# Splitting expert weights during the first attention, and a new matmul order in the first routing

## The chip, the cores and the metric

The program runs on one core of a Trainium2 chip (eight cores in two dies; the other seven are idle). The core has five engines, each with its own in-order queue: TensorE (PE, its weight loads are shown as PEld), VectorE (DVE), ScalarE (ACT), GpSimd (POOL) and SyncE (SP, which issues most DMAs). They meet only through semaphores. The metric is the time of one execution on the device, in microseconds; lower is better.

## What is computed

Two transformer layers over 16 sequences of 256 tokens with 256 features, each layer a cross attention to 77 context rows and a mixture of experts. The change touches the first layer and the start of the second:

```python
x = x + L0_xattn(layernorm(x), ctx, ...)   # 16 heads of 16, q and k normalised per head
x = x + L0_ffn(layernorm(x), router, w13, w2)
#   router_logits = x @ router (8 experts), top 2, softmax over the two
#   gate, up = split(x_sorted @ w13[e]); out = (silu(gate) * up) @ w2[e]; scatter-add with weights
x = x + L1_xattn(layernorm(x), ctx, Wq, bq, Wk, bk, Wv, bv, Wo, bo)
x = x + L1_ffn(layernorm(x), ...)          # 32 experts, top 4, and a shared expert
```

## The kernel before

The 4096 tokens are NT = 32 tiles of 128. The phases follow each other, with a barrier of all engines between them: `qkv_phase` (0 to 114 us), `attention0_phase` (to 384 us), `route0_phase` (to 486 us), `moe0_phase` (to about 880 us), then `attention1_phase`, `route1_phase`, `moe1_phase`, `sum_phase`.

*First attention.* The work is a pipeline of half-steps u = 0 to 74. A tile has two head groups, so tile t's scores are made in half-steps 2t and 2t+1 (NU = 64 in all), and its later stages lie a fixed number of half-steps behind. Each engine runs a function `half(u)`, and the order of the statements in it is the order of its queue. The parts that matter here, in the order in which each engine has them:
- PE: scores of u (L713), transposes of the probabilities of u-1 (L724), products with v of u-2 (L741), then for even u (called E below) the transposes at L750 and L759 and the router matmul L775, for odd u (O) the output projection L767 and the transposes L786.
- DVE: maximum (L615) and subtraction (L620) of u. In O then reciprocal, normalisation (L629, L633), the residual sum x1 (L649) and its moments (L138, L143). In E the layer norm's `apply` (L153) for the tile t with u = 8+2t, and then the top 8 of the router logits (L656, L462 to L467).
- ACT: copy prT (L670) of u-1, Exp (L675) of u, then in E oT (L689), in O the raw copy L682 and xnT (L696).
- POOL runs two half-steps ahead in its counting. In even u: every second tile `kblk` (L583, two operations) and the copy of v (L589), then q_s (L592) and xb (L599). In odd u = 9+2t: `ln.invert` (L116, L118), from which DVE's `apply` of half-step 8+2t takes its factor.

The expert weights w13 (8 experts, 16384 columns of 128 partitions, 8.4 MB) are loaded by SP at the start of this phase.

*First routing.* `Router.vector` is one chain on DVE: one-hot masks (L889, L894), counts from PE (L904 on), slots, `begun` (L939), then 64 pairs of one-hot rows (L946, L948), each of which PE adds to the token table (L856). DVE may be eight pairs ahead. Beside it `KeysValues` prepares keys and values of the second attention: folds of weight matrices (L1003 to L1024), 12 key matmul groups (L1049; banks alternate) and 8 value groups (L1061 and L1064; a single bank). `Split` splits w13 for a more exact product: ACT rounds a chunk of 1024 columns into `w13_low` (L1099), POOL subtracts it from the weights (L1110), ACT rounds the weights in place (L1104); 16 chunks, one for each of ACT's first 16 key or value events. `w13_low` lies where the queries lay, so it can't be written before the attention has ended.

Names in the trace: `w` is whatever lies in the weights' memory, `psum` any bank, `kv` the keys and values.

## Time and profile before

| | us |
|---|---|
| median of 3 runs | 1625.63 (1623.92 to 1628.16) |
| the profiled execution | 1629.08 |
| its span in the trace | 1627.2 |
| first attention | 115 to 384 |
| first routing | 384 to 486 |

Over the whole span PE is busy 86%, DVE 52%, ACT 32%, POOL 40%; the mean granted TensorE clock is 0.904 of the full one. The page lists by slices how busy each engine was; a table of stretches gives the same for any interval; a timeline lists the instructions of an engine in order, with the idle time before each in brackets and whoever ended it. PE records of 32-bit matmuls come in two for each instruction, so x4 there means two matmuls.

### The profile page before, as it was taken

Reading aid. Unit: us, or ns where it says so; the run is one execution under the profiler, and the core shown is the slowest. Engines: PE = TensorE matmul, PEld = TensorE weight load, DVE = VectorE, ACT = ScalarE, POOL = GpSimd, SP = SyncE. Lnnn points to the kernel's source line nnn. Section 1 sums busy time; section 2 is a strip of 40 time slices with the busy share of each in tenths; the row PEclk is TensorE's granted clock in tenths of the full one; section 3 lists DMA queues with packets and bytes.
Section 4 is the critical chain, followed back from the end, with each engine's and each line's share of the span. In section 5 each row is a group of like instructions: output and inputs, shape, how many; then the busy total and the mean of one; then the engine's idle time right before and its main releaser. Section 6 shows DMA issues by size and latency. Waiting matters only on the chain. (4 is left out here: it accounts for less than half of the span.)

```text
span 1627.2 us, 28768 instructions
## 1 busy us (share of the span) xinstructions
PE 1402.8 (86%) x7581; PEld 1062.9 (65%) x7583; DVE 849.2 (52%) x2251; ACT 522.7 (32%) x1082; POOL 650.7 (40%) x809
## 2 busy tenths in 40 slices
PE   7968999997789999999994787778599999989960
PEld 4646777774337888888883666634378888854540
DVE  4854888876832332222233677689723333335543
ACT  1544555554512222222221222321033333311100
POOL 1212444433502111111103666333265555517776
PEclk9988999997659999999997778889899999999985
DMA  2216111111103111111114844211165555755543
GB/s 85 65 45 277 50 50 57 58 52 34 42 0 110 49 50 50 52 52 52 51 40 140 276 126 129 91 62 33 44 232 161 162 161 162 144 130 173 160 149 116
DMA packets 106241, 161.43 MB, mean 99 GB/s; under 512 B 16067, under 2 KB 86340, under 8 KB 103878
## 3 DMA queue, kind: packets, MB, share of 16 engines
q1 hardware_dynamic: 81654, 92.84, 16.7%
q0 software_dynamic: 20352, 55.60, 12.9%
q10 hardware_dynamic: 4176, 12.27, 2.2%
q8 instruction: 28, 0.46, 0.1%
q14 instruction: 31, 0.25, 0.1%
HBM read 107.70 MB, written 52.96 MB: 99 GB/s over the span
## 5 line engine op out<-in xcount | busy, mean ns | idle before, releaser
L1860 POOL DMA_INDIRECT m_xg<-t_xn,token x160 | 151.3, 946 | 102.6 <-PE psum L1952 68.4
L2024 POOL DMA_INDIRECT su_yg<-t_y,slot x128 | 125.0, 977 | 69.6 <-issue 34.4
L1964 PE MATMUL psum<-gu,m_xT 128*128 x640 | 152.4, 381 | 0.0
L1216 POOL DMA_INDIRECT m_xg<-t_xn,token x54 | 51.3, 950 | 242.2 <-PE psum L1303 206.4
L1338 PE MATMUL psum<-w,m_hT 128*128 x576 | 136.3, 380 | 0.8 <-ACT m_hT L1257 0.8
L1276 DVE TENSOR_TENSOR m_h<-psum,m_h 128x512 f32<-128x512 f32 x72 | 49.8, 692 | 163.9 <-ACT m_h L1251 163.9
L1964 PEld LDWEIGHTS psum<-gu,m_xT 128*128 128x128 f32 x640 | 116.2, 192 | 12.7
L1317 PE MATMUL psum<-w,m_xT_high 128*128 x288 | 120.6, 419 | 0.0
L1923 DVE TENSOR_TENSOR m_h<-psum,m_sg 128x256 f32<-128x256 f32 x80 | 34.0, 425 | 159.7 <-ACT m_sg L1902 159.7
L1317 PE MATMUL psum<-w_low,m_xT_high 128*128 x288 | 114.3, 397 | 0.0
L1317 PE MATMUL psum<-w,m_xT_low 128*128 x288 | 114.1, 396 | 0.0
L1338 PEld LDWEIGHTS psum<-w,m_hT 128*128 128x128 f32 x576 | 103.8, 190 | 12.4 <-issue 1.2
L670 ACT ACTIVATE at_prT<-psum 77x1024 f32<-77x1024 f32 x64 | 65.3, 1020 | 103.6 <-PE psum L724 103.6
L713 PE MATMUL psum<-at_kblk,at_q_s 128*128 128x308 f32 x256 | 82.1, 444 | 14.6 <-POOL at_q_s L592 8.7
L1251 ACT ACTIVATE m_h<-psum 128x512 f32<-128x512 f32 x72 | 43.0, 597 | 152.8 <-PE psum L1317 152.8
L1434 POOL DMA_INDIRECT at_yg<-t_y,slot x64 | 65.0, 1016 | 54.5 <-POOLq L96 38.9
L1985 PE MATMUL psum<-dn,m_hT 128*128 x320 | 82.6, 381 | 1.7 <-DVE m_y L1931 1.2
L1257 ACT ACTIVATE m_hT<-psum 128x512 f32<-128x512 f32 x72 | 43.0, 597 | 114.0 <-PE psum L1338 114.0
L1645 PE MATMUL psum<-xn4T,sg_w 128*128 128x512 f32 x128 | 66.5, 645 | 14.8 <-DMA sd_w<-in_sd 9.1
L1655 PE MATMUL psum<-sd_w,sh_h 128*128 128x256 f32 x256 | 66.8, 408 | 10.2 <-DVE su_kept L1710 10.2
L946 DVE TENSOR_SCALAR r_at_lo<-iota,r_lo 128x128 f16<-128x128 f16 x192 | 66.8, 348 | 16.6 <-PE psum L856 16.6
L1895 ACT ACTIVATE m_xT<-psum 128x512 f32<-128x512 f32 x80 | 47.8, 597 | 76.8 <-PE psum L1952 76.2
(277 smaller groups left out, 3082.9 us busy)
## 6 DMA issues: line engine op xcount, KB each, us to landing
t_y<-m_y SPq DMA_DIRECT2D x80, 256.0 KB, 2.2
w<-in_w SPq DMA_DIRECT2D x8, 1024.0 KB
t_x<-at_x SPq DMA_DIRECT2D x64, 128.0 KB, 1.9
gu<-in_gu ACTq DMA_DIRECT2D x8, 1024.0 KB
t_y<-top_v SPq DMA_DIRECT2D x36, 128.0 KB, 1.7
t_y<-top_i SPq DMA_DIRECT2D x36, 128.0 KB, 1.7
w<-in_x SPq DMA_DIRECT2D x16, 256.0 KB, 2.7
at_x_in<-in_x SPq DMA_DIRECT2D x32, 128.0 KB
```

Source lines behind the costliest of these rows:

```text
L670: act.activation(prT[p][0:LK, :].rearrange("p (a k) -> p a k", a=2), ps_tp[0:LK, :, :], ACT.Copy)\
L713: last = pe.matmul(ps_s[:, a, 0:HW], q_s[p][:, gr * P:(gr + 1) * P], kblk[b.mod(2)][:, (2 * gr + a) * HW:(2 * gr + a + 1) * HW], start=Tru ...
L946: dve.tensor_scalar(self.at_lo[i][:, :], g.iota16[:, 0:P], self.lo[:, bass.ds(c.n, 1)], None, ALU.is_equal)
L1317: last = pe.matmul(ps_gu[p][:, half, :], x[p][:, tile], w[:, at], start=(c == 0 and w is w13_high and x is xT_high), stop=(c == DC - 1 and ...
L1338: last = pe.matmul(ps_y[:, 0:D], hT[:, c * P:(c + 1) * P], g.w2[:, bass.ds(ex * (MC * D) + c * D, D)], start=(c == 0), stop=(c == MC - 1))
L1434: pool.indirect_dma_start(out=yg[k][p][:, :], out_offset=None, in_=g.y0, in_offset=bass.IndirectOffsetOnAxis(ap=g.slot[:, at:at + 1], axis ...
L1645: last = pe.matmul(ps[:, :], w[:, d * MS + m * P:d * MS + (m + 1) * P], g.xn4T[:, bass.ds(block.n * 512 + (d * NTOK + self.t0 * P), 512)], ...
L1655: last = pe.matmul(self.ps_y[:, 0:D], self.h[4 * t.div(4).mod(2) + m][:, q * P:(q + 1) * P], g.sd_w[:, m * D:(m + 1) * D], start=(m == 0), ...
L1860: pool.indirect_dma_start(out=xg[p][:, k * D:(k + 1) * D], out_offset=None, in_=g.xn4, in_offset=bass.IndirectOffsetOnAxis(ap=g.token[:, a ...
L1964: last = pe.matmul(ps_gu[p][:, k * 2 * M1:(k + 1) * 2 * M1], xT[p][:, at:at + P], g.gu[:, bass.ds(ex[k] * (DC * 2 * M1) + c * 2 * M1, 2 * ...
L1985: last = pe.matmul(ps_y[p][:, k * D:(k + 1) * D], hT[j.mod(HELD)][:, k * P:(k + 1) * P], g.dn[:, bass.ds(ex[k] * D, D)], start=True, stop= ...
L2024: pool.indirect_dma_start(out=yg[p][k][:, :], out_offset=None, in_=g.y1, in_offset=bass.IndirectOffsetOnAxis(ap=g.slot[:, at:at + 1], axis ...
```

## The change

- The split of w13 moves into the first attention, in 64 chunks of 256 columns. In half-step u ACT rounds chunk u-8 into one of four buffers `low` (this comes last in ACT's half-step), POOL subtracts chunk u-9, ACT stores the result of chunk u-10 to DRAM by a DMA and rounds the weights of that chunk in place. POOL's subtraction stands behind q_s and ahead of xb and `ln.invert`. The routing then loads the low parts, 8.4 MB, from DRAM by eight DMAs on SP's queue; the class `Split` is gone.
- In the routing, PE makes the counts first, then the folds, then opens the table, and puts one key or value group behind every three table matmuls. Keys were before the table. The softmax over the top two (`weights` on DVE, Exp on ACT) moves from the end to the start.
- The value bias is no longer added by a matmul with ones in each value group (L1061), but is copied once by DMA into a 78th row of v1; the second attention's probabilities get a row of ones (a memset at its start) and its matmul contracts over 78 rows.

```diff
@@ -529,6 +532,16 @@
             s = u.shift(-skew)
             return s.div(2) if s.mod(2) == 0 and s.within(NU) else None
 
+        T_HIGH, T_LOW, T_ROUND = 8, 9, 10
+
+        def chunk_at(u, skew):
+
+            i = u.shift(-skew)
+            return i if i.within(CHUNKS) else None
+
+        def chunk(i):
+            return g.w13[:, bass.ds(i.n * CHUNK, CHUNK)]
...
             for e in range(E0):
-                sp.dma_start(g.w13[:, e * n:(e + 1) * n], g.ins["w13"][:, e * n:(e + 1) * n]).then_inc(s_next, 16)
+                sp.dma_start(g.w13[:, e * n:(e + 1) * n], g.ins["w13"][:, e * n:(e + 1) * n]).then_inc(s_w13, 16)
...
@@ -563,7 +576,9 @@
             for p in range(2):
                 sp.wait_ge(x1_st[p], NT // 2 * 16)
                 sp.wait_ge(xn_st[p], NT // 2 * 16)
-            sp.wait_ge(s_next, (12 + E0) * 16)
+            sp.wait_ge(s_next, 12 * 16)
+            for st in low_st:
+                sp.wait_ge(st, CHUNKS // 4 * 16)
...
@@ -590,6 +605,10 @@
 
                     wait_alone(pool, s_mm, t.shift(-1).n * 2, passed[1])
                     pool.tensor_copy(q_s[p][:, :], g.qT_all[:, bass.ds(t.n * D, D)]).then_inc(q_ready, 1)
+                i = chunk_at(u, T_LOW)
+                if i is not None:
+                    pool.wait_ge(w_high, i.n + 1)
+                    pool.tensor_tensor(low[i.mod(4)][:, :], chunk(i), low[i.mod(4)][:, :], ALU.subtract).then_inc(w_low, 1)
...
+                i = chunk_at(u, T_ROUND)
+                if i is not None:
+                    act.wait_ge(w_low, i.n + 1)
+                    act.dma_start(g.w13_low_d[:, bass.ds(i.n * CHUNK, CHUNK)], low[i.mod(4)][:, :].bitcast(F32))\
+                        .then_inc(low_st[i.mod(4)], 16)
+                    act.activation(chunk(i).bitcast(F32R), chunk(i), ACT.Copy).then_inc(w_round, 1)
+                i = chunk_at(u, T_HIGH)
+                if i is not None:
+                    if i.loop is None and i.off == 0:
+                        act.wait_ge(s_w13, E0 * 16)
+
+                    wait(act, low_st[i.mod(4)], i.div(4).n * 16)
+                    act.activation(low[i.mod(4)][:, :], chunk(i), ACT.Copy).then_inc(w_high, 1)
...
@@ -897,6 +933,7 @@
             dve.tensor_tensor(halves[0], onehot[:, :, 0, :], onehot[:, :, 1, :], ALU.add)
             link(dve.tensor_tensor(halves[1], onehot[:, :, 2, :], onehot[:, :, 3, :], ALU.add))
             dve.tensor_tensor(mask, halves[0], halves[1], ALU.add).then_inc(self.s_mask, 1)
+        weights(dve, link)
         dve.wait_ge(self.s_count, 1)
...
 
         dve.wait_ge(self.s_expert, 1)
         link(dve.tensor_scalar(g.expert[0:1, 0:NS], self.ps_pos[0:1, 0, 0:NS], -1.0, None, ALU.add))
-        weights(dve, link)
         dve.wait_ge(self.s_pair, NT * K + 1)
...
         wait(pe, self.v_out, i)
         for a in range(2):
             out = self.bank_v[0:LK, a * D:(a + 1) * D]
-            pe.matmul(out, g.ones[0:1, 0:LK], self.vb[0:1, :], start=True, stop=False)
             for c in range(DC):
                 at = (c * NB + 2 * i + a) * LK
                 last = pe.matmul(out, self.ctxT[:, at:at + LK], self.vo[:, c * D:(c + 1) * D],
-                                 start=False, stop=(c == DC - 1))
+                                 start=(c == 0), stop=(c == DC - 1))
         last.then_inc(self.v_mm, 1)
...
@@ -1121,15 +1126,21 @@
...
         @block.sync
         def _(sp):
-            sp.wait_ge(kv.f_mm, kv.FOLDS)
+            n = E0 * DC * 2 * M0 // LOW
+            for i in range(LOW):
+                sp.dma_start(g.w13_low[:, i * n:(i + 1) * n].bitcast(F32), g.w13_low_d[:, i * n:(i + 1) * n]).then_inc(s_low, 16)
+            sp.wait_ge(kv.f_out, kv.FOLDS)
+
+            sp.dma_start(g.v1[LK:LK + 1, :].rearrange("p (b d) -> p b d", d=D),
+                         kv.vb.unsqueeze(1).broadcast_to([1, NB, D])).then_inc(s_vb, 16)
             sp.wait_ge(kv.k_out, NB // kv.KB)
             sp.dma_start(g.beta, kv.beta[0:1, :]).then_inc(s_beta, 16)
             sp.wait_ge(s_beta, 16)
@@ -1139,6 +1150,8 @@
             sp.wait_ge(kv.k_mm, len(kv.pieces))
             load_w2(sp, g, W2_LATE, W2_FIRST, s_w2)
             sp.wait_ge(s_w2, 16 * (E0 - W2_LATE))
+            sp.wait_ge(s_vb, 16)
+            sp.wait_ge(s_low, 16 * LOW)
...
         def _(act):
+            act.wait_ge(r.s_wdiff, 1)
+
+            act.activation(r.wexp[:, :], r.wsum[:, :], ACT.Exp).then_inc(r.s_wexp, 1)
             kv.folded(act)
             for event in range(kv.events):
-                split.scalar(act, event)
                 kv.scalar(act, event)
-            act.wait_ge(r.s_wdiff, 1)
-
-            act.activation(r.wexp[:, :], r.wsum[:, :], ACT.Exp).then_inc(r.s_wexp, 1)
-
-        @block.gpsimd
-        def _(pool):
-            split.gpsimd(pool)
 
         @block.tensor
         def _(pe):
             PAIRS = NT * K0
+            EACH = PAIRS // kv.events
+            r.tensor_counts(pe)
             kv.fold_keys(pe)
-            r.tensor_counts(pe)
             kv.fold_values(pe)
-            kv.keys(pe, 0, len(kv.pieces))
             r.tensor_table_open(pe)
 
             for i in range(PAIRS):
                 r.tensor_table(pe, At(None, 0, i))
-                if (i + 1) % (2 * PAIRS // NB) == 0:
-                    kv.values(pe, i // (2 * PAIRS // NB))
+                if (i + 1) % EACH == 0 and i // EACH < kv.events:
+                    n = i // EACH
+                    if n < len(kv.pieces):
+                        kv.keys(pe, n, n + 1)
+                    else:
+                        kv.values(pe, n - len(kv.pieces))
             r.tensor_table_close(pe)
...
 
         @block.vector
         def _(dve):
+            for i in range(2):
+                dve.memset(prT[i][:, :], 1.0).then_inc(pr_ones, 1)
...
@@ -1522,6 +1536,8 @@
                     act.wait_ge(p_t, t.n + 1)
 
                     wait(act, wo_mm, t.shift(-1).n)
+                    if t.loop is None and t.off < 2:
+                        act.wait_ge(pr_ones, t.off + 1)
                     act.activation(prT[p][0:LK, :], ps_t[0:LK, 0:P], ACT.Copy).then_inc(p_out, 1)
...
-                    pe.matmul(ps_wo[p][:, 0:D], prT[p][0:LK, :], g.v1[0:LK, bass.ds(b.n * D, D)], start=False, stop=True)\
+
+                    pe.matmul(ps_wo[p][:, 0:D], prT[p][0:LK + 1, :], g.v1[0:LK + 1, bass.ds(b.n * D, D)],
+                              start=False, stop=True)\
                         .then_inc(wo_mm, 1)
```

On POOL, in the attention's half-steps ahead of the loop, this stood in a row before (`at_xb` is the residual input plus bias, `at_ln_rstd` the inverse deviation):

```order
L592 COPY at_q_s<-qT_all 128x256
L599 TENSOR_TENSOR at_xb<-at_x_in,at_bp 128x256
L116 TENSOR_SCALAR at_ln_rstd<-at_ln_mv 128x1
L118 TENSOR_TENSOR at_ln_rstd<-at_ln_rstd,minus_half 128x1
L583 TENSOR_TENSOR at_kblk<-kv,at_hmask 128x616 x2
L589 COPY w<-kv 77x272
```

and now, on the same engine at the same place (`at_low` is one of the four buffers):

```order
L607 COPY at_q_s<-qT_all 128x256
L611 TENSOR_TENSOR at_low<-w,at_low 128x256
L618 TENSOR_TENSOR at_xb<-at_x_in,at_bp 128x256
L611 TENSOR_TENSOR at_low<-w,at_low 128x256
L116 TENSOR_SCALAR at_ln_rstd<-at_ln_mv 128x1
L118 TENSOR_TENSOR at_ln_rstd<-at_ln_rstd,minus_half 128x1
L598 TENSOR_TENSOR at_kblk<-kv,at_hmask 128x616 x2
L604 COPY w<-kv 77x272
```

A subtraction, with its wait for ACT, has moved in ahead of each xb and each pair L116, L118.

On ACT, one E and one O half-step of the same part, before (`w<-w` is Exp, `w<-psum` the raw copy):

```order
L670 ACTIVATE at_prT<-psum 77x1024
L675 ACTIVATE w<-w 128x616
L689 ACTIVATE at_oT<-psum 128x256
L670 ACTIVATE at_prT<-psum 77x1024
L675 ACTIVATE w<-w 128x616
L682 ACTIVATE w<-psum 128x512
```

and now:

```order
L689 ACTIVATE at_prT<-psum 77x1024
L694 ACTIVATE w<-w 128x616
L708 ACTIVATE at_oT<-psum 128x256
L719 DMA t_w_low<-at_low 128x256
L721 ACTIVATE w<-w 128x256
L728 ACTIVATE at_low<-w 128x256
L689 ACTIVATE at_prT<-psum 77x1024
L694 ACTIVATE w<-w 128x616
L701 ACTIVATE w<-psum 128x512
L715 ACTIVATE at_xnT<-psum 128x256
```

The store, the rounding (L721) and the copy that POOL waits for (L728) stand behind oT.

On PE, the start of the routing, before (`r_at_hi,r_at_lo` is a table matmul, L1049 a key, L1061 and L1064 a value):

```order
L1003 MATMUL psum<-w 128x384 x4
L1008 MATMUL psum<-bkv,w 128x1 x6
L848 MATMUL psum<-w,r_tri 128x256
L849 MATMUL psum<-w,r_ones 128x256
L1018 MATMUL psum<-w 128x256 x4
L1022 MATMUL psum<-w,ones 1x256
L1024 MATMUL psum<-w,bkv 1x256 x2
L1049 MATMUL psum<-w 128x308 x24
L862 MATMUL psum<-r_begun,r_ones 128x72
L864 MATMUL psum<-iota,r_zero 128x72
L856 MATMUL psum<-r_at_hi,r_at_lo 128x72 x8
L1061 MATMUL psum<-w,ones 77x256
```

and now:

```order
L884 MATMUL psum<-w,r_tri 128x256
L885 MATMUL psum<-w,r_ones 128x256
L1039 MATMUL psum<-w 128x384 x4
L1044 MATMUL psum<-bkv,w 128x1 x6
L1054 MATMUL psum<-w 128x256 x4
L1058 MATMUL psum<-w,ones 1x256
L1060 MATMUL psum<-w,bkv 1x256 x2
L898 MATMUL psum<-r_begun,r_ones 128x72
L900 MATMUL psum<-iota,r_zero 128x72
L892 MATMUL psum<-r_at_hi,r_at_lo 128x72 x3
L1085 MATMUL psum<-w 128x308 x2
L892 MATMUL psum<-r_at_hi,r_at_lo 128x72 x3
```

The counts come first, and the keys stand one by one between table matmuls instead of 24 in a row ahead of them.

## Rows read from the trace of the kernel before

**Rows 1.** table of stretches (us, then busy us and count per engine, PEclk, DMA share, GB/s)
```profile
384.00:486.00 102.00, 81.12 (x247) 39.70 (x247) 66.65 (x161) 42.40 (x59) 37.36 (x16) 0.62 0.06 21
```

**Rows 2.** timeline (start us, us, engine, line, what, [idle before <-releaser]), PE, attention
```profile
244.00 1.20 PE L713 MATMUL psum<-at_kblk,at_q_s 128*128 128x308 f32 x4
...
251.48 1.20 PE L713 MATMUL psum<-at_kblk,at_q_s 128*128 128x308 f32 x4
```

**Rows 3.** timeline, DVE, attention
```profile
247.30 0.41 DVE L153 TENSOR_SCALAR at_xn<-at_x,at_ln_mv,at_ln_rstd 128x256 f32<-128x256 f32 x1
...
249.03 0.80 DVE L615 TENSOR_REDUCE at_mx<-psum 128x8 f32<-128x616 f32 x1
...
254.27 0.82 DVE L153 TENSOR_SCALAR at_xn<-at_x,at_ln_mv,at_ln_rstd 128x256 f32<-128x256 f32 x1
```

**Rows 4.** timeline, POOL, attention
```profile
245.51 0.22 POOL L116 TENSOR_SCALAR at_ln_rstd<-at_ln_mv 128x1 f32<-128x1 f32 x1 [2.89 <-DVE at_ln_mv L143]
245.82 0.57 POOL L118 TENSOR_TENSOR at_ln_rstd<-at_ln_rstd,minus_half 128x1 f32<-128x1 f32 x1
...
246.69 0.73 POOL L599 TENSOR_TENSOR at_xb<-at_x_in,at_bp 128x256 f32<-128x256 f32 x1
...
253.72 2.45 POOL L583 TENSOR_TENSOR at_kblk<-kv,at_hmask 128x616 f32<-128x616 f32 x2
```

**Rows 5.** timeline, ACT, attention
```profile
246.19 1.02 ACT L670 ACTIVATE at_prT<-psum 77x1024 f32<-77x1024 f32 x1 [1.45 <-PE psum L724]
247.41 0.72 ACT L675 ACTIVATE w<-w 128x616 f32<-128x616 f32 x1 [0.20 <-DVE w L620]
248.04 0.36 ACT L689 ACTIVATE at_oT<-psum 128x256 f32<-128x256 f32 x1
```

**Rows 6.** timeline, all engines, start of the attention
```profile
142.71 1.27 PE L713 MATMUL psum<-at_kblk,at_q_s 128*128 128x308 f32 x4 [0.38 <-DVE w L620]
...
144.02 0.80 DVE L615 TENSOR_REDUCE at_mx<-psum 128x8 f32<-128x616 f32 x1 [0.83 <-PE psum L713]
...
153.07 1.49 PE L713 MATMUL psum<-at_kblk,at_q_s 128*128 128x308 f32 x4 [3.32 <-POOL at_kblk L583]
...
154.36 1.91 PE L724 MATMUL psum<-ident,w 128*77 128x128 f32 x8
...
157.99 1.20 PE L713 MATMUL psum<-at_kblk,at_q_s 128*128 128x308 f32 x4
```

**Rows 7.** timeline, all engines, start of the routing
```profile
384.66 5.22 PE L1003 MATMUL psum<-w 128*128 128x384 f32 x8 [2.22 <-PEq L96]
...
391.39 0.60 DVE L904 COPY w<-psum 128x256 f32<-128x256 f32 x1 [5.20 <-PE psum L849]
...
395.02 4.57 PE L1049 MATMUL psum<-w 128*128 128x308 f32 x16 [0.46 <-ACT w L1040]
...
395.99 7.11 POOL L1110 TENSOR_TENSOR w_low<-w,w_low 128x1024 fp32r<-128x1024 f32 x3 [16.48 <-ACT w_low L1099]
```

**Rows 8.** timeline, PE, routing
```profile
409.77 1.30 PE L1049 MATMUL psum<-w 128*128 128x308 f32 x4 [0.99 <-ACT kv L1075]
...
429.41 1.99 PE L1064 MATMUL psum<-w 128*77 128x256 f32 x4
...
434.18 0.68 PE L856 MATMUL psum<-r_at_hi,r_at_lo 128*128 128x72 f16 x8
435.06 1.13 PE L1061 MATMUL psum<-w,ones 1*77 1x256 f32 x2 [0.20 <-ACT kv L1079]
...
481.17 0.26 PE L868 MATMUL psum<-iota,r_zero 128*128 128x72 f16 x1
```

**Rows 9.** timeline, DVE, routing
```profile
410.29 2.13 DVE L939 TENSOR_SCALAR r_begun<-iota,r_base_col 8x72 bf16<-8x72 f32 x1
...
426.20 0.23 DVE L946 TENSOR_SCALAR r_at_lo<-iota,r_lo 128x128 f16<-128x128 f16 x1
```

**Rows 10.** the page's slices: GB/s of all DMA in 40 equal slices of the span
```profile
GB/s 85 65 45 277 50 50 57 58 52 34 42 0 110 49 50 50 52 52 52 51 40 140 276 126 129 91 62 33 44 232 161 162 161 162 144 130 173 160 149 116
```

More of the change, by code:

```diff
@@ L505, in attention0_phase @@
         ix = [sb(f"ix{i}", [P, 8], U32) for i in range(2)]
-        s_w, s_next = sem("s_w"), sem("s_next")
+        low = [sb(f"low{i}", [P, CHUNK], F32R) for i in range(4)]
+        s_w, s_next, s_w13, w_high, w_low, w_round = (sem(n) for n in (
+            "s_w", "s_next", "s_w13", "w_high", "w_low", "w_round"))
         s_x, x1_st, xn_st = ([sem(f"{n}{i}") for i in range(2)] for n in ("s_x", "x1_st", "xn_st"))
+        low_st = [sem(f"low_st{i}") for i in range(4)]
         v_ready = sem("v_ready")
@@ L789, in _ @@
             steps(pe, FIRST, NU, TOTAL, BODY, half)
+CHUNKS = 64
+CHUNK = E0 * DC * 2 * M0 // CHUNKS
 class Router:
@@ L1123, in route0_phase @@
         kv = KeysValues(nc, ctx, sem, g, g.bank[5:7], g.bank[7])
-        split = Split(sem, g.w13[:, :], g.w13_low[:, :], 16)
-        s_w2, s_beta = sem("w2"), sem("s_beta")
+        s_w2, s_beta, s_low, s_vb = (sem(n) for n in ("w2", "s_beta", "s_low", "s_vb"))
+        LOW = 8
         block = ctx.enter_context(nc.Block())
@@ L1365, in attention1_phase @@
         x3, xm, xmT = ring("x3_", [P, D]), ring("xm", [P, D]), ring("xmT", [P, D])
-        s_w, s_next = sem("s_w"), sem("s_next")
+        s_w, s_next, pr_ones = sem("s_w"), sem("s_next"), sem("pr_ones")
         passed = [sem(f"passed_{n}") for n in ("dve", "pool", "act")]
@@ L2096, in __init__ @@
         self.x1, self.x2, self.x3, self.xs = (scratch[n] for n in ("x1", "x2", "x3", "xs"))
-        self.xn, self.xn4, self.y0, self.y1, self.beta = (scratch[n] for n in ("xn", "xn4", "y0", "y1", "beta"))
+        self.xn, self.xn4, self.y0, self.y1, self.beta, self.w13_low_d = (
+            scratch[n] for n in ("xn", "xn4", "y0", "y1", "beta", "w13_low"))
 def program(nc, dram_in, out, scratch):
```

22 lines of the change are left out of this document (2 added, 20 removed).

## The prediction

> **What bounds the kernel now.** I read the page's slices first, then a table of stretches, then the timeline engine by engine, in the attention (115 to 384 us) and in the routing (384 to 486 us). In the routing TensorE stands at a mean granted clock of 0.62 and moves 21 GB/s [rows 1]; this is the stage that the change wants to shorten. In the attention a tile of 128 tokens is two half-steps, which I call E (even, with the DVE's `apply`) and O (odd). The score matmul of E starts at 244.00 and the next E's at 251.48, so a tile takes 7.48 us [rows 2], and PE hardly pauses: PE bounds it. The reader is to see in [rows 3 to 5] how little room there is beside PE: POOL inverts the variance at 245.51 to 246.39, DVE applies it at 247.30 behind its own subtraction, and the O half's maximum follows at 249.03. So POOL's result is 0.9 us early, and DVE has almost no idle time.
>
> **Part 1, the split inside the attention.** Per half-step ACT gets a rounding copy into `low`, a DMA issue and a rounding of the weights in place; POOL gets one subtraction of 256 columns. By engine totals there is room (ACT and POOL are half idle). The order speaks otherwise. POOL's subtraction of chunk u-9 stands ahead of `ln.invert` in POOL's half-step u, and it waits for the copy of that chunk, which is the last thing ACT does in half-step u-1. `ln.invert` of POOL's half-step u feeds `apply` of DVE's half-step u-1, and behind `apply` in DVE's queue stand the top-8 work and the maximum of the next half. So in every tile a new ring closes: subtraction of E, exp of E, oT, rounding, copy (ACT), subtraction and inversion (POOL), apply and top-8 (DVE), maximum and subtraction of O, scores of the next E. Nothing in it overlaps. Its length, from the start of E's score matmul:
> - the maximum starts at +1.31 (142.71 to 144.02 [rows 6]); it and the subtraction take 0.80 each, with 0.03 between: +2.94;
> - exp waits for prT, which starts 2.19 after the scores and takes 1.02: +3.2. oT 0.63 later: +3.83 [rows 5];
> - round and copy are 256 columns each; oT, of that size, takes 0.36 and starts overlap by some 0.1. Estimate: they start at 4.1 and 4.4, the copy ends at +4.8. The DMA issue lies under oT;
> - POOL's subtraction: `xb`, same size, takes 0.73 [rows 4]; a quarter of the old 1024-column one would be 0.59 (7.11 us for three [rows 7]). I take 0.7: +5.6. Inversion 0.88 (245.51 to 246.39): +6.5;
> - apply starts 0.13 later: +6.6; from apply to the O maximum 1.73 [rows 3]: +8.4; maximum and subtraction another 1.63: +10.0; next scores 0.15 behind: +10.1.
>
> So 10.1 instead of 7.5: +2.65. In every second tile POOL goes on to kblk at once, and apply has to wait for the first kblk: in the trace kblk starts at 253.72 (two in 2.45) and apply ends at 255.09 [rows 3, 4], 1.37 behind; after the change that puts the end of apply at +7.8, not +7.0, and the period at 10.9: +3.45. Mean +3.05. The ring acts in the tiles from half-step 8 to 62, 28 of them: 28 x 3.05 = **+85 us**. Bounds: +74 if kblk never blocks, +94 with 0.3 us more on ACT.
>
> Of this the Trainium skill (TensorE: Matmul & The Clock Gate, HAM oscillation) says that a loop whose waits recur can lose the clock again in every turn; by it the term would be the upper bound, +36.
>
> **The tail** after the last scores (half-steps 64 to 74) has the same wait four times, about 1 us each since exp is gone, and a last store of 2 us: **+6**, bounds 3 and 8. The loads of the weights had landed long before half-step 8, so waiting for them costs nothing.
>
> **Part 2, the routing.** The three engines now:
> - DVE. In the stretch before, every DVE operation on SBUF took 2.1 to 2.4 us, as long as one POOL subtraction (7.11 for three), for example `begun` at 410.29; alone such an operation takes 0.23 [rows 7, 9]. Without POOL the chain from L904 to `begun` is some 25 short operations, about 7 us. The weights, moved ahead of it, cost 1.3 us under the counts. L904 waited 5.20 us for counts queued behind the key folds and starts at 391.39 [rows 7]; with the counts first it starts at about 387.5, `begun` is there at about 395.
> The row shows that a short DVE operation is held for a whole POOL operation, and the Trainium skill (SBUF — State Buffer, SBUF: two separate sides) says of it that the port pair of the two is an exclusive lock. By that rule the 64 new POOL subtractions could each hold a DVE operation, up to 0.7 us; by the trace they fall where DVE idles or reads PSUM (maximum and subtraction keep 0.80 beside kblk), so I add nothing; with the rule on one per tile the sum would be 20 us more.
> - PE. It bounds the stage. Folds took from 384.66 to 395.02 with the counts within [rows 7]. Counts first, waiting for the mask (386.2): folds end at 396.7. Then 64 table matmuls with 12 keys and 8 values among them. Four keys took 4.57 at the full clock [rows 7]; with three table matmuls 1.3 each: 15.6, to 412.4. A value is now four matmuls (the ones matmuls are gone): two took 1.99 at the low clock, and the next starts overlap by some 0.1, so 3.8, or 1.9 at the full. Between values table work and the wait for the single bank take 0.88 (434.18 to 435.06) [rows 8]. So 2.8 or 4.7 each: 22 or 38, and the end at 435 or 450. I take the middle, 442. Before, the last table matmul ended at 481.43 [rows 8]: -39.
> - The end. ACT's last Exp and DVE's weights no longer follow: -1.4.
> - SP. The low parts, 8.4 MB, are loaded from DRAM. Slice 4 of the page moved 277 GB/s [rows 10]: 30 us, done at 415, before PE is. The value-bias row, beta and the late W2 loads queue behind it and need a few microseconds: hidden by PE until 435.
>
> Sum **-40**, bounds -48 (full clock) and -18 (low clock throughout: keys 2.55 each, end at 465). The bias row of v1 (78 rows of contraction instead of 77), the memset and its wait in the second attention lie in the start of that stage: 0.
>
> **Sum.** 85 + 24 + 6 - 40 = +75. The profiled execution took 1629.1 us (span 1627.2) and the median of the three runs is 1625.6, so 1704 on the first and **1701** on the second. Bounds: 74 + 0 + 3 - 48 = +29, and 94 + 36 + 8 - 18 = +120: 1655 to 1746.
>
> **The rivals.**
> - *The ring isn't there, or short.* If ACT's copy came early enough for POOL to invert within the 0.9 us of room, only the routing would count: 1625.6 - 40 + 3 = 1589. It decides at 1.4 us per tile (40 / 28): below that the change gains, and at about it nothing shows. For it: ACT and POOL are half idle. Against: the order of the queues, which no idle share changes. 0.05, and 0.02 for the point where the two cancel.
> - *The clock stays low through the attention.* Then a tile is 7.48 us of PE work at half speed, 15 us: +7.5 x 28 = +210, less 40, plus 6: 1801. For: the fall feeds itself if the slow PE delays oT, and the ring with it. Against: at the low clock PE is busy nearly all the time, and after 157.99 it had the full clock back. 0.07.
> - *The routing doesn't get shorter as it should*, since the low clock holds through the table (from 430 us it held although PE was busy), or the load of the low parts takes until the end: gain 15 instead of 40: 1726, in the range. 0.10.
> - *The wait costs DVE more than the ring tells* and a tile takes more than 11.7 us: beyond 1746, 0.05.
>
> **How the numbers follow.** My forecast (1675 to 1735) has 0.71. With the rivals, slower by over 0.3% (5 us, about what a measurement of this kernel can tell from no change) has 0.93, the same 0.02, faster 0.05. The range 1655 to 1746 leaves out the first rival with its break-even, the second and the last: 0.19.
>
> **What would show it.** In the new profile: the distance from one E score matmul to the next (10.1 and 10.9 expected, more where the clock fell); PE idle before L745 with the DVE subtraction as its releaser; POOL's L611 waiting for ACT's L728; DVE's apply (L153) waiting for POOL some 3.5 us after its subtraction; the clock between 0.8 and 0.9 in the attention; the last scores near 470 us instead of 360. In the routing: DVE operations of 0.2 us, no 2.3 us ones, the end some 58 us after its start instead of 98. The forecast is wrong if the tile period stays under 9 us, or if the routing still takes over 80 us.

## The result, and the profile after

| | us |
|---|---|
| before, median of 8 runs | 1627.62 (1623.92 to 1632.02) |
| after, median of 8 runs | 1703.32 (1697.84 to 1707.07) |
| ratio | 1.0459, 95% interval 1.0437 to 1.0481 |
| span of the profiled execution | 1703.9 (before 1627.2) |

The change makes the kernel 4.6% slower. Two stages moved, in opposite directions. I take four marks from the timelines: the first E scores, the scores of half-step 62, the first operation of the routing, the first matmul of the expert stage.

| stretch | before | after | difference |
|---|---|---|---|
| start to first scores of half-step 8 | 153.07 | 151.49 | -1.6 |
| half-steps 8 to 62 (27 tiles) | 203.1 | 315.0 | +111.9 |
| half-step 62 to 63 | 3.6 | 5.4 | +1.8 |
| half-step 63 to the routing | 24.8 | 37.1 | +12.3 |
| routing, to the first matmul of the experts | 104.9 | 51.9 | -53.0 |
| the rest | 1137.6 | 1143.0 | +5.3 |
| sum | 1627.2 | 1703.9 | +76.7 |

The last 5.3 us have no cause in the change that I can show: the second attention, from its first to its last output matmul, took 157.4 us before and 160.5 after, and from 156.9 to 161.6 us in the kernels below, with the bias row and without. The second routing took 114.9 us before and 119.0 after, and 115.0 to 119.0 in the kernels below; it was 119.0 too in e_route, which has the attentions of the kernel before.

**The attention.** The table of stretches of the kernel after (us, then busy us and count per engine, granted clock, DMA share, GB/s):

```profile
170.00:250.00 80.00, 63.21 (x504) 47.07 (x504) 43.38 (x114) 40.35 (x77) 31.67 (x53) 0.89 0.18 58
250.00:330.00 80.00, 63.61 (x477) 47.67 (x478) 42.23 (x105) 39.10 (x76) 29.41 (x48) 0.85 0.17 57
```

PE is busy for 63 us of 80, DVE for 54% and ACT for half of the time: no engine is the bound, and all of them wait. Who waits for whom is in the waits of 170 to 466 us:

```profile
engine line waited for: us in total, times, longest us
POOL at_low L611 <- ACT at_low L728: 176.4, 50, 5.3
DVE at_xn L153 <- POOL at_ln_rstd L118: 111.3, 25, 5.1
ACT w L694 <- DVE w L639: 83.8, 26, 3.8
...
PE psum L745 <- DVE w L639: 54.6, 25, 2.3
```

Read upward it is the ring: PE for DVE, ACT for DVE, DVE for POOL, POOL for ACT. One turn of it in the timeline of all engines, which answers to [rows 2 to 5] (start, us, engine, line, what, idle before and its releaser):

```profile
239.95 1.30 PE L745 MATMUL psum<-at_kblk,at_q_s 128*128 128x308 f32 x4 [2.18 <-DVE w L639]
...
241.09 1.73 PE L756 MATMUL psum<-ident,w 128*77 128x128 f32 x8
...
242.95 0.80 DVE L639 TENSOR_TENSOR w<-psum,at_mx 128x616 f32<-128x616 f32 x1
...
243.85 0.70 ACT L694 ACTIVATE w<-w 128x616 f32<-128x616 f32 x1
...
245.17 0.38 ACT L708 ACTIVATE at_oT<-psum 128x256 f32<-128x256 f32 x1 [0.61 <-PE psum L791]
...
246.17 0.40 ACT L728 ACTIVATE at_low<-w 128x256 fp32r x1
...
246.75 0.72 POOL L611 TENSOR_TENSOR at_low<-w,at_low 128x256 fp32r<-128x256 f32 x1 [3.14 <-ACT at_low L728]
...
247.75 0.57 POOL L118 TENSOR_TENSOR at_ln_rstd<-at_ln_rstd,minus_half 128x1 f32<-128x1 f32 x1
...
248.35 0.46 DVE L153 TENSOR_SCALAR at_xn<-at_x,at_ln_mv,at_ln_rstd 128x256 f32<-128x256 f32 x1 [4.60 <-POOL at_ln_rstd L118]
...
249.03 0.41 PE L818 MATMUL psum<-ident,at_xn 128*128 128x128 f32 x2
...
250.84 0.80 DVE L639 TENSOR_TENSOR w<-psum,at_mx 128x616 f32<-128x616 f32 x1
...
251.70 1.39 PE L745 MATMUL psum<-at_kblk,at_q_s 128*128 128x308 f32 x2 [2.26 <-DVE w L639]
```

`apply` starts 4.60 us after DVE was free, and the tile takes 11.75 us instead of 7.48. The first transposes after PE's pause take 1.73 us where the O half's, at the full clock, take 1.04. From 215 us on this is so in every tile: tiles are 11.4 to 12.3 us. Two that kept the clock, at 195.00 and 205.24, are 10.24 us (no kblk) and 10.77 us (kblk).

**The routing.** DVE's operations are short again; the rows answer to [rows 9] and [rows 7]:

```profile
511.81 0.59 DVE L941 COPY w<-psum 128x256 f32<-128x256 f32 x1
...
518.66 0.25 DVE L976 TENSOR_SCALAR r_begun<-iota,r_base_col 8x72 bf16<-8x72 f32 x1
```

And PE, which answers to [rows 8], with keys and then values between threes of table matmuls:

```profile
521.90 1.28 PE L1085 MATMUL psum<-w 128*128 128x308 f32 x4
523.02 0.26 PE L892 MATMUL psum<-r_at_hi,r_at_lo 128*128 128x72 f16 x3
523.11 1.28 PE L1085 MATMUL psum<-w 128*128 128x308 f32 x4
...
537.86 1.95 PE L1099 MATMUL psum<-w 128*77 128x256 f32 x8 [0.58 <-ACT kv L1114]
539.65 0.26 PE L892 MATMUL psum<-r_at_hi,r_at_lo 128*128 128x72 f16 x3
540.49 1.95 PE L1099 MATMUL psum<-w 128*77 128x256 f32 x8 [0.58 <-ACT kv L1114]
...
555.58 0.20 PE L904 MATMUL psum<-iota,r_zero 128*128 128x72 f16 x1
560.91 0.69 PE L1315 MATMUL psum<-ident,m_xg 128*128 128x128 f32 x2 [5.13 <-DMA m_xg<-t_xn,token]
```

A key comes every 1.21 us, a value group every 2.63 us, at a granted clock of 1.00 throughout, and the table closes 46.8 us after the start of the stage (555.78 less 509.02), where it was 96.8 us before.

### The profile page after: what moved, and what is told of

Read it like the earlier page. It is cut to its first block and busy times, and to the rows that moved or that the text cites. A ratio compares the mean times of both kernels' runs of the same rounds, so it can differ in the third digit from the quotient of the medians.

```text
span 1703.9 us, 29166 instructions
## 1 busy us (share of the span) xinstructions
PE 1416.4 (83%) x7549; PEld 1080.0 (63%) x7551; DVE 820.8 (48%) x2253; ACT 540.2 (32%) x1178; POOL 660.1 (39%) x857
## 5 line engine op out<-in xcount | busy, mean ns | idle before, releaser
L745 PE MATMUL psum<-at_kblk,at_q_s 128*128 128x308 f32 x256 | 97.6, 511 | 72.3 <-DVE w L639 60.1
L611 POOL TENSOR_TENSOR at_low<-w,at_low 128x256 fp32r<-128x256 f32 x64 | 46.3, 725 | 214.7 <-ACT at_low L728 209.3
L745 PEld LDWEIGHTS psum<-at_kblk,at_q_s 128*128 128x128 f32 x256 | 50.1, 218 | 92.8 <-DVE w L639 58.2
L153 DVE TENSOR_SCALAR at_xn<-at_x,at_ln_mv,at_ln_rstd 128x256 f32<-128x256 f32 x32 | 23.9, 746 | 137.1 <-POOL at_ln_rstd L118 137.1
L756 PEld LDWEIGHTS psum<-ident,w 128*77 128x77 f32 x512 | 77.1, 180 | 18.7 <-issue 5.9
L756 PE MATMUL psum<-ident,w 128*77 128x128 f32 x512 | 83.9, 319 | 3.1 <-ACT w L694 3.1
```

Of the source, the lines that this page charges most:

```text
L745: last = pe.matmul(ps_s[:, a, 0:HW], q_s[p][:, gr * P:(gr + 1) * P], kblk[b.mod(2)][:, (2 * gr + a) * HW:(2 * gr + a + 1) * HW], start=Tru ...
L756: last = pe.transpose(ps_tp[0:LK, h // 4, (h % 4) * P:(h % 4 + 1) * P], pr[p][:, h * LK:(h + 1) * LK], g.ident[:, :])
```

## The experiments

My theory: the ring makes the tile long, the clock falls in the pause that it leaves, and the gain of the routing is independent of it and real. The rivals: the work itself costs (engine time, DMA, POOL and DVE in each other's way); the clock doesn't matter since PE isn't the bound; in the routing, the order of the matmuls alone is what gains, or the missing Split alone.

**1. Open the ring: e_late, e_skew, e_late4, e_order.**

```diff
-        T_HIGH, T_LOW, T_ROUND = 8, 9, 10
+        T_HIGH, T_LOW, T_ROUND = 8, 10, 11
...
                 if t is not None:
                     ln.invert(pool, t)
+                i = chunk_at(u, T_LOW)
+                if i is not None:
+                    pool.wait_ge(w_high, i.n + 1)
+                    pool.tensor_tensor(low[i.mod(8)][:, :], chunk(i), low[i.mod(8)][:, :], ALU.subtract).then_inc(w_low, 1)
```

This is e_late, with eight buffers. e_skew has the first two lines and the eight buffers only, e_late4 both edits and four buffers, e_order the place only, with the old distances.

> The changed kernel with POOL's subtraction at the end of POOL's half-step, behind ln.invert, and one half-step later (chunk u-10, ACT's store and rounding chunk u-11), with eight low buffers in place of four. Nothing of the split's work is left out. Theory (a ring of waits from DVE's subtraction over ACT's first rounding and POOL's subtraction to ln.invert and DVE's apply makes the tile long): the ring is open, E scores come every 7.5 to 7.9 us as before, the TensorE clock stays at 1.00 in the middle of the attention, and nearly the whole gain of the routing is left: 1627.6 - 50 + at most 12 = 1578 to 1590 us. Rival (it is the work itself that costs: 64 more operations on POOL, 128 on ACT, DMA traffic, or POOL holding DVE up): tiles stay at 9 us or more, and the time above 1630 us. Rival (the store's round trip becomes the next ring): PE waits behind ACT for low_st, tiles 8 to 9 us, about 1600 to 1625 us.

> As e_late, but the subtraction keeps its place in POOL's half-step (behind q_s, ahead of xb and ln.invert); only the distance is one half-step more and there are eight low buffers. Theory: the wait for ACT's rounding is what closes the ring, not the place in the queue, so this too is 1578 to 1595 us, with DVE's apply at most 0.7 us later than in e_late (one subtraction on POOL ahead of ln.invert). Rival (the place counts: 0.7 us of POOL ahead of the invert in each tile is on DVE's path): 0.7 us in each of 32 tiles, 22 us over e_late.

> As e_late (subtraction behind ln.invert, one half-step later), but with the four low buffers of the changed kernel. ACT's rounding of chunk i then waits for the store of chunk i-4, issued one half-step earlier in its own queue, some 3.5 us before; such a store lands after 1.8 us. Theory: hidden, the same as e_late, 1579 to 1592 us. Rival (the store's round trip under load becomes a wait of ACT): 0.5 us or more in each half-step, above 1605 us.

> The changed kernel with only the place of POOL's subtraction moved behind ln.invert; distances (8, 9, 10) and four buffers as in the changed kernel. Theory: ln.invert no longer waits for ACT's rounding, but kblk and q_s of the next half-step do: in every second tile kblk (2.45 us) starts only when the subtraction of the E half-step's chunk is done, about 7.2 us after the E scores, so that such a tile takes about 10 us and the others 7.5 to 8: mean 8.9 in place of 11.7, the attention about 70 us shorter than in the changed kernel, 1600 to 1640 us, and PE's long wait is for kblk or q_s of POOL in every second tile. Rival (POOL's load and not its waits): no less than 1690 us.

| | us | ratio to before, same chip | mean tile, half-steps 8 to 62 |
|---|---|---|---|
| before | | 1 | 7.52 |
| after | 1703.32 | 1.0459 (1.0437 to 1.0481) | 11.67 |
| e_late | 1585.09 | 0.9684 (0.9661 to 0.9707) | 7.63 |
| e_late4 | 1584.41 | 0.9699 (0.9674 to 0.9725) | 7.58 |
| e_skew | 1588.43, one run | | 7.69 |
| e_order | 1600.69, one run | | 8.17 |

Beside these kernels the kernel before was measured again each time. It took 1634.25 us beside e_late, e_skew, e_order and e_warm, 1636.05 us beside e_late4, e_high, e_keysfirst and e_route, and 1632.16 us beside e_row and e_bias. The whole time of a kernel is to be held against these, and stretches of the traces are compared with the kernel after.

In half-steps 8 to 62 the same work costs 112 us in one order and 1.6 to 2.9 us in another (e_late4 and e_late against before). The stretch of e_late:

```profile
170.00:350.00 180.00, 179.91 (x1714) 141.98 (x1716) 151.90 (x383) 135.67 (x263) 109.93 (x178) 1.00 0.26 88
```

PE is busy for 179.91 of 180 us at the full clock, with ACT 75% and DVE 84% busy beside it. So the rival of the work falls. One half-step of distance opens the ring; given that, the place in POOL's queue is worth some 3 us at most (e_skew is a single run), not 22. Four buffers are enough: the store's round trip doesn't show. The place alone, with the old distances (e_order), opens this ring too and takes the mean tile from 11.67 to 8.17 us, most of the way, but leaves a shorter one: the wait moves, as expected, to the next tile's q_s behind kblk:

```profile
252.44 1.30 PE L745 MATMUL psum<-at_kblk,at_q_s 128*128 128x308 f32 x4 [1.11 <-POOL at_q_s L607]
```

But the kblk tiles take 8.75 us, not the 10 that I expected. I had added the subtraction to the ring's times of the slow kernel; with short tiles POOL's own subtraction starts at 248.53, kblk at 249.22 and q_s ends 3.1 us later, and only 1.11 us of that is late.

What remains in e_late is DVE held by POOL. Its tile that starts at 275.95 takes 7.65 us, and in it (DVE, then POOL):

```profile
279.27 0.99 DVE L153 TENSOR_SCALAR at_xn<-at_x,at_ln_mv,at_ln_rstd 128x256 f32<-128x256 f32 x1
...
281.26 0.65 DVE L467 COPY top_i<-at_ix 128x8 uint32 x1
```

```profile
278.35 0.73 POOL L621 TENSOR_TENSOR at_low<-w,at_low 128x256 fp32r<-128x256 f32 x1
...
279.38 0.73 POOL L614 TENSOR_TENSOR at_xb<-at_x_in,at_bp 128x256 f32<-128x256 f32 x1
...
281.17 0.72 POOL L621 TENSOR_TENSOR at_low<-w,at_low 128x256 fp32r<-128x256 f32 x1 [1.06 <-ACT at_low L728]
```

The subtraction pushes q_s and xb back, and `apply` lies beside xb and ends only behind it, 0.58 us longer than the 0.41 us in [rows 3]; the copy of the indices, 0.17 us in the changed kernel, ends with the subtraction beside it. That agrees with the Trainium skill (SBUF — State Buffer, SBUF: two separate sides), whose exclusive lock I had weighed at 20 us. By the stretches it came to at most 3 us; probably most of what DVE loses is its spare time (it is busy for 84%).

**2. The clock: e_warm.**

```diff
                         last = pe.transpose(ps_x[:, c * P:(c + 1) * P], xn[p][:, c * P:(c + 1) * P], g.ident[:, :])
                     last.then_inc(x_t, 1)
+                    if u.mod(2) == 1 and u.shift(-2).within(NU):
...
+                        for h in [h for _ in range(3) for h in range(HG)]:
...
+                            last = pe.matmul(ps_raw[at:at + DH + 1, quarter * P:(quarter + 1) * P],
+                                             v_b[b.mod(2)][0:LK, c:c + DH + 1], prT[p][0:LK, h * P:(h + 1) * P], start=True, stop=True)
+                        last.then_inc(pv_mm, 1)
```

> The changed kernel with 24 more matmuls on PE in each O half-step, behind the transposes of L818: the eight products with v of that half-step repeated three times into the same place, so that the output is the same. They fill some 1.9 us of the 2.2 us that PE idles ahead of the next E scores. Theory (the clock is lowered after each of these idle stretches, and the low clock lengthens the ring by 1.2 to 1.5 us in nearly every tile): the granted clock is 1.00 in the middle of the attention, tiles are 10.2 us, those with kblk 10.8, and the time falls by about 27 times 1.2 = 32 us, to 1665 to 1680 us, although PE does more. Rival (the clock doesn't matter because PE isn't in the ring): 1697 to 1710 us. Rival (the added matmuls delay the E scores): above 1710 us.

1676.79 us, one run, 2.6% above the kernel before beside it. 27 tiles take 285.7 us: mean 10.58, 29.3 us less than in the changed kernel, although PE does 24 matmuls more in each. The pause is down to 0.8 us and the clock stays:

```profile
243.16 1.50 PE L828 MATMUL psum<-at_prT,w 77*17 77x128 f32 x48
245.50 1.30 PE L745 MATMUL psum<-at_kblk,at_q_s 128*128 128x308 f32 x4 [0.83 <-DVE w L639]
246.64 1.04 PE L756 MATMUL psum<-ident,w 128*77 128x128 f32 x8
```

Tiles with kblk take 10.78 us, the others 10.0 or 10.5, and three in which the clock still fell 11.5 to 12.3. So at least 29 of the 112 us are the clock, and at most 83 the ring at the full clock. The clock fell in 23 of the 27 tiles of the kernel after (those of more than 11 us) and in 3 here, so a fall costs 1.2 to 1.5 us in its tile.

**3. The ring's length: e_high.** ACT's copy moves to right behind exp; the ring stays closed.

```diff
                     act.activation(pr[p][:, :], pr[p][:, :], ACT.Exp).then_inc(exp_done, 1)
+                i = chunk_at(u, T_HIGH)
...
+                    wait(act, low_st[i.mod(4)], i.div(4).n * 16)
+                    act.activation(low[i.mod(4)][:, :], chunk(i), ACT.Copy).then_inc(w_high, 1)
```

> The changed kernel with ACT's rounding copy of chunk u-8 moved in ACT's queue from the end of the half-step to right behind exp; everything else, POOL's order, the distances and the four buffers, as in the changed kernel. This makes the ring shorter by what stood between the end of exp and the copy (in the sample tile exp ended at 244.57 and the copy started at 246.17: 1.6 us) and leaves it closed. Theory (the ring's length is the tile's length): 27 tiles are 1.6 us shorter, -43 us, to about 1655 to 1665 us; if the shorter idle time of PE (0.6 to 1 us in place of 2.2) no longer costs the clock, tiles are 8.7 to 9.2 us, and the time is 1625 to 1645 us. Rival (ACT's order within the half-step doesn't matter, only whether the chunk is waited for in the same half-step): no change, 1697 to 1710 us.

1660.63 us, one run, 1.5% above the kernel before beside it. The mean tile is 10.16 us, 1.51 shorter, which is 40.7 us in 27 tiles. Time and mean tile are those that I expected, but not for the reason that I gave. The 1.6 us between exp and the copy were read in a tile at the low clock. In the tile at the full clock that starts at 195.00 in the kernel after, exp ends at 199.20 and the copy starts at 199.70, and POOL's subtraction comes 5.28 us after the E scores; in e_high it comes 4.49 us after them. So the ring is 0.8 us shorter, and from 190 us on the tiles at the full clock are 9.4 to 10.0 us without kblk and 10.2 with it, where they were 10.24 and 10.77. The rest of the 40.7 us goes with the clock: it falls in 5 of the 27 tiles, not in 23. PE's pause stays at 2.1 to 2.3 us in 16 of the 27 tiles and is 0.3 to 1.7 in the others, as in these two:

```profile
251.89 0.41 PE L818 MATMUL psum<-ident,at_xn 128*128 128x128 f32 x2
254.48 1.30 PE L745 MATMUL psum<-at_kblk,at_q_s 128*128 128x308 f32 x4 [2.18 <-DVE w L639]
...
263.90 1.30 PE L745 MATMUL psum<-at_kblk,at_q_s 128*128 128x308 f32 x4 [1.68 <-DVE w L639]
```

Where PE's last work ahead of the pause (L818) waits for `apply` itself, the pause is the way from `apply` over top-8, maximum and subtraction, 2.2 us in both kernels; it gets shorter where PE comes to L818 later than `apply` ends. Why the clock holds in most tiles although many pauses are as long as before, these traces don't show.

**4. The routing: e_keysfirst, e_route, e_row.** e_keysfirst is the changed kernel with PE's old order of keys, table and values:

```diff
             kv.fold_values(pe)
+            kv.keys(pe, 0, len(kv.pieces))
             r.tensor_table_open(pe)
...
-                if (i + 1) % EACH == 0 and i // EACH < kv.events:
...
+                if (i + 1) % (2 * PAIRS // NB) == 0:
+                    kv.values(pe, i // (2 * PAIRS // NB))
```

> The changed kernel with PE's old order in the routing: all 12 key groups ahead of the table, one value group behind every eight table matmuls. Counts first, the early weights, the missing Split and the bias row stay. It asks how much of the 50 us that the routing got shorter is the interleaving. Theory (it was POOL's subtractions that held DVE, and the low clock, not the order of keys and table): the 12 keys take 14.5 us in one piece, then the table with the values takes 8 times 3.3 us, DVE's pace, so the routing gets 5 us longer, or up to 17 if the clock falls at the values: 1705 to 1720 us. Rival (the interleaving is what made it short): most of the 50 us comes back, above 1735 us.

1706.57 us, one run. The table closes at 557.35, 1.6 us later than in the changed kernel, in a routing that starts within 0.1 us of the same moment. The interleaving is worth about 2 us.

e_route is the kernel before with the new order of weights, counts, keys, values and table, and with Split kept:

```diff
+            r.tensor_counts(pe)
             kv.fold_keys(pe)
-            r.tensor_counts(pe)
             kv.fold_values(pe)
-            kv.keys(pe, 0, len(kv.pieces))
...
+                if (i + 1) % EACH == 0 and i // EACH < kv.events:
```

> The kernel before with the new order of the routing only: weights and counts first, one key or value group behind every three table matmuls. Split stays in the routing (16 chunks of 1024 columns on ACT and POOL), the attention is that of before, and the value bias stays a matmul. Theory (each of DVE's operations is held for a whole subtraction of POOL, 2.3 us, and the table pairs now release the key groups, these ACT's roundings, and these POOL's subtractions): an event takes about 3.6 us in place of 1.3, the table ends some 95 us after the start of the routing, and nearly nothing is gained: 1615 to 1635 us. Rival (the new order alone brings the gain): 1580 to 1595 us.

1641.69 us, ratio 1.004 (1.0021 to 1.0059): slower than before, and above my range. DVE first is quick and then held as soon as POOL subtracts (its timeline, and POOL's, of e_route):

```profile
395.05 0.23 DVE L947 TENSOR_SCALAR r_at_lo<-iota,r_lo 128x128 f16<-128x128 f16 x1
395.21 2.40 DVE L949 TENSOR_SCALAR r_at_hi<-iota,r_hi,tokval 128x72 f16<-128x72 f16 x1
...
411.38 2.41 DVE L947 TENSOR_SCALAR r_at_lo<-iota,r_lo 128x128 f16<-128x128 f16 x1
```

```profile
395.20 6.98 POOL L1110 TENSOR_TENSOR w_low<-w,w_low 128x1024 fp32r<-128x1024 f32 x3 [17.35 <-ACT w_low L1099]
406.66 11.68 POOL L1110 TENSOR_TENSOR w_low<-w,w_low 128x1024 fp32r<-128x1024 f32 x5 [4.49 <-ACT w_low L1099]
```

The keys now wait for held pairs, so the first value group starts at 435.53, and the clock stands at 0.50 from there on. A group takes the 6.7 us that its bias matmuls and the others need at that clock, and the table closes at 488.8. From the first operation of the stage to the first matmul of the experts it is 112.7 us, 7.8 more than before.

The same trace shows that a low clock doesn't always stay low. After a pause of 4.41 us the keys start at it and are back at the full one by the fourth:

```profile
402.69 2.40 PE L1049 MATMUL psum<-w 128*128 128x308 f32 x4
...
405.07 2.40 PE L1049 MATMUL psum<-w 128*128 128x308 f32 x4
...
407.46 1.77 PE L1049 MATMUL psum<-w 128*128 128x308 f32 x4
...
409.16 1.28 PE L1049 MATMUL psum<-w 128*128 128x308 f32 x4
```

The value groups start at the low clock after pauses of 3.21 and 2.29 us and stay there for 53 us, though PE is busy for 41.9 of the first 45.

e_row is the kernel before with the bias row alone:

```diff
-            pe.matmul(out, g.ones[0:1, 0:LK], self.vb[0:1, :], start=True, stop=False)
...
-                                 start=False, stop=(c == DC - 1))
+                                 start=(c == 0), stop=(c == DC - 1))
```

> The kernel before with only the bias row of the change: no bias matmul in the value groups, the row copied by a DMA, the memset and 78 rows in the second attention. The table order, the Split in the routing and the attention are those of before. Theory 1 (the clock stays where DVE's slow stretch left it, at half): each of the 8 value groups is shorter by two bias matmuls of 1.13 us, so the time falls by 18 us, ratio 0.989, and the granted clock stays 0.50 from 440 to 480 us. Theory 2 (without the one-partition matmuls the clock comes back): a group takes 2.7 to 3.5 us in place of 6.5, the time falls by 24 to 30 us, ratio 0.982 to 0.985, and the clock is 1.00 in that stretch.

1605.91 us, ratio 0.9834 (0.9814 to 0.9854): 26 to 27 us from the part that looked smallest, 22.9 of them in the stage by its marks (82.0 us, 104.9 before). The time is that of theory 2, and the clock comes back, though by steps and not from the start of the values. First the kernel before (a stretch of the table of stretches, and PE's timeline), then PE's timeline of e_row:

```profile
455.00:475.00 20.00, 19.39 (x60) 8.94 (x60) 9.31 (x49) 3.52 (x6) 0.00 (x0) 0.50 0.00 0
```

```profile
458.18 1.13 PE L1061 MATMUL psum<-w,ones 1*77 1x256 f32 x2
459.24 1.99 PE L1064 MATMUL psum<-w 128*77 128x256 f32 x4
```

```profile
429.05 3.68 PE L1063 MATMUL psum<-w 128*77 128x256 f32 x8
...
433.40 2.58 PE L1063 MATMUL psum<-w 128*77 128x256 f32 x8 [0.20 <-ACT kv L1078]
...
440.38 2.56 PE L1063 MATMUL psum<-w 128*77 128x256 f32 x8
...
448.44 1.93 PE L1063 MATMUL psum<-w 128*77 128x256 f32 x8
```

and the stretch of e_row from the end of its second group to the end of the table:

```profile
435.00:459.00 24.00, 17.61 (x101) 10.95 (x100) 22.60 (x90) 9.47 (x13) 6.51 (x3) 0.93 0.00 1
```

Before, PE is busy for 19.39 of 20 us and stays at 1.2 GHz. In e_row it comes out of the same slow stretch at the same low clock (3.68 us for the first group), is at 2.4 GHz for part of each group from the second to the fourth (2.56 to 2.59 us), and for good from the fifth.

**5. The one-partition matmuls: e_bias, e_bias_again, e_bias128.** e_bias is e_late4 with the line that e_row removes put back; e_bias_again is the same kernel once more. e_bias128 makes the same matmul over 128 partitions:

```diff
-            pe.matmul(out, g.ones[0:1, 0:LK], self.vb[0:1, :], start=True, stop=False)
+            pe.matmul(out, g.ones[:, 0:LK], self.vbz[:, :], start=True, stop=False)
```

> e_late4 with the bias row undone: each value group adds the bias again by a matmul with a row of ones (contraction over one partition), and the second attention contracts over 77 rows. It asks why the value groups ran at the full clock in the changed kernel (1.93 us for four matmuls) and at the low one before. Theory 1 (the clock had fallen before, in DVE's slow stretch, and did not come back; in the changed kernel nothing makes it fall): the values stay at the full clock, each group costs two bias matmuls of 0.57 us more, 8 times 1.1 us = 9 us: 1584 + 9 = 1590 to 1597 us. Theory 2 (the one-partition matmuls among the value groups are what brings the clock down or keeps it there): groups take 6.5 us as before in place of 2.6, 31 us more, 1608 to 1622 us, with a granted clock of 0.5 from about 420 us on.

> The kernel e_bias once more, for another profiled execution: its executions lay between 1592 and 1614 us, and the profiled one was the shortest, with the full clock at the values. Theory (in the long executions the clock falls among the value groups with the one-partition matmuls, as in the kernel before): the time is again 1590 to 1615 us in each execution; if the profiled one is above 1600 us, its granted clock is 0.50 to 0.7 from some point in the value groups on, a group then takes 6.5 us and not 3.9. Rival (the difference lies elsewhere): a profiled execution above 1600 us shows 3.9 us for all eight value groups.

> e_bias with the bias matmul over all 128 partitions: lhs is the full ones tile, rhs a tile that holds the bias in row 0 and zeros in the other 127 rows, so that the number of matmuls and columns, the waits and the result are the same as in e_bias. Theory (a matmul that uses one partition of 128 counts for little with whatever sets the clock): the clock stays at 1.00 among the values in every execution and the time is 1590 to 1596 us with no execution above 1600. Rival (the length of the groups or the waits for ACT behind them set it): the executions scatter between 1592 and 1614 us as in e_bias.

| | each execution, us | mean granted clock |
|---|---|---|
| e_bias | 1592.07, 1609.58, 1614.44, 1607.69, 1608.59 | 0.927, 0.912, 0.909, 0.914, 0.914 |
| e_bias_again | 1593.66, 1592.75, 1594.93, 1612.25 | 0.926, 0.924, 0.924, 0.909 |
| e_bias128 | 1591.45, 1590.04, 1590.75, 1592.00 | 0.924, 0.925, 0.924, 0.925 |
| e_late, e_late4 (no bias matmul) | 1579.29 to 1588.28, eight | 0.919 to 0.928 |

Five of nine executions with the one-partition matmuls are 13 to 22 us longer than the other four, at a lower mean clock; with 128 partitions none of four is. Both profiled executions of e_bias were short ones and show the full clock throughout (in each half of a group 0.65 us for the bias matmul and 1.09 us for the two others; a group every 3.95 us). So the expectation of e_bias held in neither of its two forms for all executions, and in which stretch the long ones lost their clock no trace shows. With the kernel before, e_row and e_route it points to the value groups. If the padding changed nothing, five long executions among thirteen would leave out all four of e_bias128 in about 1 case of 10. The short executions also show that the one-partition matmuls don't bring a full clock down each time; that they keep a low one low is what the four kernels suggest. I call this likely and not settled.

## Why the prediction came out as it did

Forecast 1701, measured 1703.3. By its steps:

- *The ring* (+85 for 28 tiles): held. It was named member by member; tiles at the full clock are 10.24 and 10.77 us where I had 10.1 and 10.9, and e_warm gives 83 us for 27 tiles. e_late shows that it is the ring (with the clock that falls in it) and not the work; e_high, that a ring 0.8 us shorter makes a tile at the full clock up to 0.8 us shorter.
- *The clock* (+24, bounds 0 and 36): a little too small, 29 us by e_warm. I had let it fall in two tiles of three; it fell in 23 of 27. My reading that it "outlived" gaps of 0.99 us was too kind as well: in the same series of keys, after such a gap, the one at 416.67 took 2.30 us. The Trainium skill (TensorE: Matmul & The Clock Gate, HAM oscillation) says that the clock can be lost again in every turn of a loop whose waits recur. The trace of the kernel after agrees, with a fall in each tile from 215 us on; in e_high, with many pauses as long, it fell in 5 tiles of 27, so neither my fraction nor "every turn" can be carried over.
- *The tail* (+6, bounds 3 and 8): missed, it was +12.3. The term that was too small is the wait, which I had put at about 1 us in each of four tiles: `apply` waits 5.2, 3.5, 2.9 and 2.2 us for POOL there, and 1.2 us each time in the kernel before. With the ring open it is gone: the tail takes 27.4 us in e_late, against 24.8 before and 37.1 after. The clock is low there (0.61 from 472 to 509 us), but it doesn't explain the length, since e_warm's tail is 37.1 us long at 0.76.
- *The routing* (-40, bound -48): missed, it was -53.0, of which -50.0 up to the table's close and -3.0 behind it, where I had -1.4. The folds ended 11 us after the start (I had 12), keys came every 1.21 us (1.3). The step that failed is the value groups, for which I took the middle between the low and the full clock, 2.8 and 4.7 us; they took 2.63 us each, all at the full clock. I had read "the low clock holds though PE is busy" off [rows 8] as a property of the stage. e_row, e_route and e_bias point to the one-partition bias matmuls that stood in those very rows and that the change removes: I had priced them by their own time alone.
- *Low parts' load, the bias row's DMA, the second attention* at nothing: nothing of them shows beyond what the later stages vary by. The load ran at 361 to 367 GB/s up to 535 us, 20 us before the table's close.
- *Nothing for POOL against DVE in the attention*: right in the changed kernel, where DVE idles 4.6 us a tile; in e_late it costs at most 3 us.

So the attention cost 124.4 us where the terms gave 115, and the routing gave 53 where they gave 40: two errors of some 10 us in opposite directions, and the total is closer than its parts deserve. Of the rivals, "the ring isn't there" priced at 1589 the kernel that e_late turned out to be (1585).

What the routing's 53 us consist of, all by the marks of the table above: e_row alone gives 22.9 of them, e_route alone takes 7.8, e_keysfirst shows 1.6 for the interleaving once Split is gone. The rest, some 38 us by difference, comes with Split's departure. That part wasn't run alone, and since the clock links the parts they need not add up.

## What to carry to other kernels

Idle engines say what work could fit, and the queues say whether it does: before adding a producer and a consumer on two engines, follow from the consumer's place what stands behind it and whether that leads back to the producer in the same step. If it does, give the pair one more step of distance; here two distances raised by one (e_skew) turned 4.6% slower into some 3% faster than before. And read the clock when a small matmul is removed or added: taking out sixteen one-partition matmuls gave 22.9 us in their stage and 26 in all, more than the 18 us that they take themselves.

## What I had not expected of the hardware

- In the kernel before the granted clock stood at 0.50 from 425 to 475 us with PE busy for 97% of 435 to 475. Without the one-partition matmuls (e_row) it came back in the same place, with PE less busy (17.6 of 24 us from 435 on, clock 0.93). How busy PE is doesn't alone decide it.
- A pause of 2.2 us that recurs every 11.7 us cost the clock in nearly every tile (0.85 over 80 us). With pauses of 0.8 us in the same ring the clock fell in 3 tiles of 27, and in e_high, where 16 of 27 pauses are still 2.1 to 2.3 us, in 5. The fall costs 0.7 us on the first transposes and some more on what follows, 1.2 to 1.5 us in its tile.
- A DVE operation of 0.17 us took 0.65 us beside a POOL subtraction of 0.72 us, one of 0.28 us took 2.40 us beside one of 2.3 us: the operation ends with POOL's.
